# Criss-cross attention on one core: the largest |x| over the partitions, found by VectorE transposes where a GpSimd reduction stood

## The chip, the core and the metric

The kernel runs on one core of a Trainium2 chip. The metric is the device time of one execution in microseconds (us). The engines are named as in the profile: PE is TensorE (PEld its weight loads), DVE is VectorE, ACT is ScalarE, POOL is GpSimd, SP is SyncE, which here only issues DMAs. A name with a q, as POOLq, is the sequencer of that engine.

## The reference

For each of 16 images x (512 channels, 64 by 64 pixels), in float32:

```python
q = einsum('bchw,oc->bohw', x, Wq) + bq          # 64 channels
k = einsum('bchw,oc->bohw', x, Wk) + bk
v = einsum('bchw,oc->bohw', x, Wv) + bv          # 512 channels
e_h = einsum('bchw,bcgw->bhwg', q, k)            # keys of the same column, diagonal -> -1e30
e_w = einsum('bchw,bchu->bhwu', q, k)            # keys of the same row
att = softmax(concatenate([e_h, e_w], axis=3), axis=3)
out_h = einsum('bcgw,bhwg->bchw', v, att[..., :64])
out_w = einsum('bchu,bhwu->bchw', v, att[..., 64:])
return gamma[0] * (out_h + out_w) + x
```

## The kernel before

The images are taken one after the other, in a loop of two images a turn on every engine. The order of work on each engine is written out by hand, and semaphores tie the engines together. One image has these stages:

- **q and k.** x is kept in SBUF. Each pair of row blocks of x is split into a high part (ACT, line 539, counted by `hi_split`) and a low part, x minus the high part (`split_low`, line 311, on DVE or on POOL, counted by `lo_split` and `lo_split_pool`). PE forms every product in three matmuls, high times high, high times low and low times high (`products`, lines 413 to 415). The splits 0 to 17 are made here, and POOL also reorders q (`turn_q`, line 812).
- **The largest |x|.** DVE takes the largest |x| of each of 8 units (`amax_of_unit`, line 662, into `amax_u`), then of the 8 numbers of a partition (line 686, into `amax_p`). POOL waits for that with a small dummy addition (`tick`, line 799) and takes the maximum over the 128 partitions with `partition_all_reduce` (line 829, into `amax_all`). DVE turns `amax_all` into power-of-two scales (lines 688 to 698: `bound`, `expo`, `v_inv`, `v_mul`, `out_mul`), counted by `scale_step`.
- **Scores.** PE multiplies q and k (lines 467 and 468), 16 groups, and ACT copies each to SBUF (line 574, `s_row` and `s_col`).
- **v.** PE makes 32 tiles of v, twelve matmuls each. Tiles 0 and 1 are made early, in the stage of q and k; 2 to 31 come after the scores. ACT takes each tile out of PSUM as a scaled fp16 high part (line 598, which needs `v_mul`), and DVE takes out the low part (line 706). PE may be four tiles ahead of DVE. Beside it ACT makes the high parts of splits 18 to 30, two tiles of v to a split, and **all low parts of splits 18 to 30 are POOL's**. Tiles 2 to 5 use the splits 16 and 17, made before; tile 6 is the first that needs split 18, tile 8 split 19, tile 10 split 20. DVE computes the softmax statistics in between (lines 711 to 747): among them the mask of the diagonal (line 714), a maximum (718), transposes (648) and the subtractions of the maximum (728). ACT adds the bias to x (line 609).
- **Application.** PE applies the probabilities to v (lines 517 to 519), first by rows, then by columns, for which v comes back through DRAM (`v_ring`<-`v_dram`), and DVE adds the result to x (lines 756 and 766). The next image is loaded meanwhile, and the result is stored.

POOL's order around the change is: the last `turn_q`, the dummy addition, the reduction, and then the splits 18 to 30 in order. Which splits are POOL's is set here:

```python
def by_pool(s):
    return s >= SPLITS or s in POOL_QK
```

and this is what a split waits for, in `split_low` and `slot_free`: its own high part, and that the tiles that used its slot are done (for split 18: four tiles of v).

```python
eng.wait_ge(hi_split, b * ALL_SPLITS + s + 1)
...
eng.wait_ge(v_mm, b * HALF + 2 * j - 2)
```

A second, single `partition_all_reduce` (line 794) runs once before the first image, over the weights' norm; it is in both kernels.

Of the kernel before, what the change touches and what calls it, by code (L numbers as in the profile page):

```python
# [26 lines left out]
ALU = mybir.AluOpType  # L27
ACT = mybir.ActivationFunctionType
F32 = mybir.dt.float32
# [3 lines left out]
AX_X = mybir.AxisListType.X  # L33
RMAX = bass.bass_isa.ReduceOp.max

P = 128
# [6 lines left out]
def criss_cross(nc, x, wqk_t, bqk, wv_t, wv, bv, gamma, out):  # L43
# [6 lines left out]
    UNITS = 8  # L50
# [22 lines left out]
    TURN_LATE = 1  # L73
    EARLY_AMAX = 1
    STATS = 12
    PITCH = W + 2

    v_dram = nc.dram_tensor("v_dram", (H, PITCH, 2 * C), F16, kind="Internal").ap()

    with ExitStack() as ctx:  # L80
        def sb(name, shape, dt):
            return ctx.enter_context(nc.sbuf_tensor(name, shape, dt))

        def sem(name):
            return ctx.enter_context(nc.semaphore(name))
# [19 lines left out]
        l1p = sb("l1p", [P, 1], F32)  # L105
        l1_all = sb("l1_all", [P, 1], F32)
        amax_u = sb("amax_u", [P, UNITS], F32)
        amax_p = sb("amax_p", [P, 1], F32)
        amax_all = sb("amax_all", [P, 1], F32)
        bound = sb("bound", [P, 1], F32)  # L110
        expo = sb("expo", [P, 1], I32)
        v_mul = sb("v_mul", [P, 1], F32)
# [63 lines left out]
        consts = sem("consts")  # L176
# [17 lines left out]
        s_mm = sem("s_mm")  # L194
        s_out = sem("s_out")
        amax_step = sem("amax_step")
        amax_done = sem("amax_done")
        stat = sem("stat")
        scale_step = sem("scale_step")
        shifted = sem("shifted")  # L200
# [16 lines left out]
        def ap(base, dims):  # L217

            return bass.AP(base.tensor, base.offset, [base.ap[0], *[list(d) for d in dims]])
# [27 lines left out]
        def unit_pixels(part, i):  # L247
            return part[:, ROWS * P * i:ROWS * P * (i + 1)]
# [34 lines left out]
        def whole(g):  # L283

            return pt_first[:, g] if g < 2 else pt_whole[:, g % 2]
# [6 lines left out]
        def by_pool(s):  # L292
            return s >= SPLITS or s in POOL_QK
# [11 lines left out]
        def split_low(eng, b, m, s):  # L305

            eng.wait_ge(hi_split, b * ALL_SPLITS + s + 1)
            if s < SPLITS:
                eng.wait_ge(x_loaded[s // 2], b * 32 + 32)
            slot_free(eng, b, s)  # L310
            eng.tensor_tensor(by_row(slot("lo", s)), x_tiles(m, rows_of(s)), by_row(slot("hi", s)).bitcast(F32),  # L311
                              ALU.subtract).then_inc(lo_split_pool if by_pool(s) else lo_split, 1)
# [91 lines left out]
        @block.tensor  # L404
        def _(pe):
            pe.wait_ge(w_split, 4)
            pe.wait_ge(consts, 3)
            pe.wait_ge(ident_made, 1)

            def products(dst, chunks):  # L410
# [215 lines left out]
        @block.vector  # L626
        def _(dve):
            dve.memset(pt[:], 0.0).then_inc(consts, 1)
            dve.memset(neg_inf[:], NEG_INF).then_inc(consts, 1)
            dve.wait_ge(w_loaded, 16 * 3)  # L630
            dve.wait_ge(w_split, 2)
# [7 lines left out]
            dve.tensor_scalar(gsc[:], gamma_sb[:], 1.0 / P_SCALE, None, ALU.mult).then_inc(l1_step, 1)  # L639
            dve.wait_ge(l1_step, 4)  # L640
            dve.wait_ge(own_step, 4)
            dve.wait_ge(consts, 3)

            def swap(dst, src):

# [5 lines left out]
            def image(b, m):  # L651
# [4 lines left out]
                def step(n):  # L656

                    dve.wait_ge(stat, b * STATS + n)

                def amax_of_unit(i):  # L660
                    dve.wait_ge(x_loaded[i], b * 32 + 32)
                    dve.tensor_reduce(amax_u[:, i:i + 1], x_rows(m, ROWS * i, ROWS), mybir.AxisListType.XY, ALU.max,
                                      apply_absolute_value=True).then_inc(amax_step, 1)
# [3 lines left out]
                for i in range(UNITS):  # L667
# [5 lines left out]
                    for lo, dst, high in ((0, q_parts[64:128], q_parts[0:64]),  # L673
                                          (64, k_low[m][64:128], k_high[m][64:128])):
                        last = dve.scalar_tensor_tensor(
                            out=unit_pixels(dst, i), in0=ps[lo:lo + 64, QK_BANK + i % 2, :],
                            scalar=bqk_sb[lo:lo + 64, :], in1=unit_pixels(high, i).bitcast(F32),
                            op0=ALU.add, op1=ALU.subtract)
# [3 lines left out]

                for i in range(EARLY_AMAX, UNITS):
                    amax_of_unit(i)
                dve.wait_ge(amax_step, b * (UNITS + 1) + UNITS)
                dve.tensor_reduce(amax_p[:], amax_u[:], AX_X, ALU.max).then_inc(amax_step, 1)
                dve.wait_ge(amax_done, b + 1)
                dve.tensor_scalar(bound[:], amax_all[:], l1_all[:, 0:1], 2.0 ** -90, ALU.mult,
                                  ALU.max).then_inc(scale_step, 1)
                dve.wait_ge(scale_step, b * 4 + 1)  # L690
                dve.tensor_scalar(expo[:], bound[:].bitcast(I32), 0x7F800000, None,
# [77 lines left out]
            with dve.Fori(0, B, 2) as b:  # L769
                for m in range(2):  # L770
                    image(b + m, m)


        @block.gpsimd
        def _(pool):
            pool.memset(ident[:], 0.0).then_inc(ident_zero, 1)
            pool.memset(zero[:], 0.0).then_inc(ident_zero, 1)
            pool.memset(own[:], 0.0).then_inc(ident_zero, 1)

            for n, semaphore in enumerate(stored[0] + stored[1] + [stored[c][0] for c in range(2, CH)]):  # L780
                pool.memset(tick[:, n + 1:n + 2], 0.0).then_inc(semaphore, 16)
            pool.wait_ge(ident_zero, 3)
            pool.affine_select(out=ident[:], in_=ident[:], compare_op=ALU.not_equal, fill=1.0, base=0,
                               pattern=[[-1, P]], channel_multiplier=1).then_inc(ident_made, 1)
            pool.wait_ge(ident_made, 1)
            for q in range(4):
                if q:
                    pool.wait_ge(own_step, q)
                part = own[32 * q:32 * q + 32, :]
                pool.affine_select(out=part, in_=part, compare_op=ALU.not_equal, fill=1.0, base=q % 2,  # L790
                                   pattern=[[-1, 64]], channel_multiplier=2).then_inc(own_step, 1)
            pool.wait_ge(own_step, 4)
            pool.wait_ge(l1_step, 2)
            pool.partition_all_reduce(l1_all[:], l1p[:], P, RMAX).then_inc(l1_step, 1)

            def wait(semaphore, value, n):

                pool.wait_ge(semaphore, value)
                pool.tensor_tensor(tick[:, n:n + 1], zero[:], zero[:], ALU.add)

            def image(b, m):
                def turn_q(i):

                    pool.wait_ge(qk_lo, b * UNITS + i + 1)
                    if i == 0:
                        pool.wait_ge(stored[2][0], b * 64 + 16)
                    for a in range(2):
                        src = ap(q_parts[:, ROWS * P * i + W * a:ROWS * P * i + W * a + 1],
                                 [(P, ROWS), (HALF, 2), (1, HALF)]).bitcast(F32)
                        dst = ap(q_cols[m][:, 0, HALF * a + ROWS * i:HALF * a + ROWS * i + 1],  # L810
                                 [(1, ROWS), (64, 2), (P, HALF)])
                        last = pool.tensor_tensor(dst, src, ap(zero[:], [(0, ROWS), (0, 2), (0, HALF)]), ALU.add)
                    last.then_inc(q_turned, 1)

                def split_next(s):
                    if by_pool(s) and s < SPLITS + 2:
                        split_low(pool, b, m, s)

                for s in range(AHEAD):
                    split_next(s)  # L820
                for i in range(UNITS):
                    split_next(2 * i + AHEAD)
                    split_next(2 * i + AHEAD + 1)
                    if i >= TURN_LATE:
                        turn_q(i - TURN_LATE)
                for i in range(UNITS - TURN_LATE, UNITS):
                    turn_q(i)
                wait(amax_step, b * (UNITS + 1) + UNITS + 1, 0)
                pool.partition_all_reduce(amax_all[:], amax_p[:], P, RMAX).then_inc(amax_done, 1)
                for s in range(SPLITS + 2, ALL_SPLITS):  # L830
                    split_low(pool, b, m, s)

                for g in range(len(APPLY)):
                    if g == 0:

                        pool.wait_ge(lo_split_pool, (b + 1) * (ALL_SPLITS - DVE_SPLITS))
                    pool.wait_ge(pt_hi, b * len(APPLY) + g + 1)
                    pool.wait_ge(pt_out, b * len(APPLY) + g + 1)
                    for a in range(2):
                        half = slice(64 * a, 64 * a + 64)  # L840
                        high, low = (pt[half, g % 2, part, :, half] for part in range(2))
                        last = pool.tensor_tensor(low, whole(g)[half], high, ALU.subtract)  # L842
                    last.then_inc(pt_lo, 1)

            with pool.Fori(0, B, 2) as b:
                for m in range(2):
                    image(b + m, m)
# [28 lines left out]
```

## Time and profile before

| | us |
|---|---|
| median of 3 runs | 3641.4 |
| lowest and highest | 3631.74 and 3646.63 |
| the profiled execution's own time | 3636.92 |
| its span | 3635.1 |
| PE busy in it | 3124.2 (86%) |
| DVE busy | 2283.0 (63%) |
| ACT busy | 1952.8 (54%) |
| POOL busy | 1407.7 (39%) |

An image takes some 222 to 230 us. The busy time of an engine says how long it worked, not whether anything waited for it; that is read from the chain that ended last and from the waits. Times in a timeline are us from the start of the span, and a row there may merge several instructions ("x2"). What stands in brackets at a row's end is the time for which the engine stood idle before it, and what ended that; "issue" there means that the profile shows nothing that the engine waited for.

### The profile page before, as it was taken

The page shows a single profiled execution, that of the slowest core. Times are in us where ns is not written, and L with a number is a line of the kernel's source. Part 1 is how long each engine was busy: PE and PEld are TensorE (multiplying, and loading weights), DVE is VectorE, ACT ScalarE, POOL GpSimd, SP SyncE. Part 2 cuts the span into 40 slices and gives each one's busy share as a digit, 9 for nine tenths or more (in the row PEclk, how much of TensorE's full clock was granted, in tenths as well). Part 3 has the DMA queues.
Part 4 walks back from the last instruction along what each step waited for, and adds up shares of the span by engine and source line. Part 5 has one row for each costly group of instructions (what it writes and reads, how often), then busy time and mean ns, then how long its engine had stood idle before and what let it go on. Part 6 is the DMA issues. An engine that isn't in the chain of part 4 may idle for free.

```text
span 3635.1 us, 67569 instructions
## 1 busy us (share of the span) xinstructions
PE 3124.2 (86%) x24064; PEld 2678.0 (74%) x24064; DVE 2283.0 (63%) x2648; ACT 1952.8 (54%) x3347; POOL 1407.7 (39%) x903
## 2 busy tenths in 40 slices
PE   6988989898897988979879798897978979789796
PEld 5777777777777777777767777787777877778776
DVE  5566665766657656576565765657556575565755
ACT  4645556455564555645456454565545645456453
POOL 4434344333344333443334433344333443344432
PEclk9999999999999999999999999999999999999998
DMA  4392653927539275392743927448283482835736
GB/s 142 82 267 88 169 187 86 294 61 183 178 84 290 58 182 177 91 287 62 191 166 91 284 61 209 146 121 256 70 211 132 126 252 70 228 121 134 238 76 203
DMA packets 514379, 577.63 MB, mean 159 GB/s; under 512 B 37344, under 2 KB 431072, under 8 KB 514016
## 3 DMA queue, kind: packets, MB, share of 16 engines
q1 hardware_dynamic: 493536, 539.36, 51.4%
q10 hardware_dynamic: 20480, 33.57, 3.4%
q8 instruction: 210, 3.44, 0.4%
q14 instruction: 153, 1.25, 0.1%
HBM read 270.80 MB, written 268.44 MB: 148 GB/s over the span
## 4 chain that ended last, share of the span: by engine, by line
PE 64%; issue 9%; DMA 9%; DVE 6%; ACT 4%; POOL 4%; ACTq 2%; SPq 1%; DVEq 0%; POOLq 0%
PE ps L413 14%; PE ps L414 14%; PE ps L415 14%; DMA v_ring<-v_dram 8%; PE ps L467 6%; PE ps L468 5%; PE ps L517 4%; PE ps L519 4%; PE ps L518 4%; POOL split_lo L311 3%; DVE xs L756 2%; ACT split_hi L539 2%; ACTq L546 2%; DVE split_lo L311 1%; DVE more_lo L311 1%
## 5 line engine op out<-in xcount | busy, mean ns | idle before, releaser
L311 POOL TENSOR_TENSOR split_lo<-xs,split_hi 128x1024 fp32r<-128x1024 f32 x288 | 743.6, 2584 | 1227.7 <-ACT split_hi L539 958.3
L413 PE MATMUL ps<-wv_hi,split_hi 128*128 128x512 f32 x2048 | 829.2, 405 | 104.4 <-POOL split_lo L311 104.4
L706 DVE SCALAR_TENSOR_TENSOR v_rows<-ps,v_mul,v_rows 128x512 f16<-128x512 f32 x512 | 376.6, 748 | 723.9 <-ACT v_rows L598 721.9
L415 PE MATMUL ps<-wv_hi,split_lo 128*128 128x512 f32 x2048 | 825.9, 403 | 0.0
L414 PE MATMUL ps<-wv_lo,split_hi 128*128 128x512 f32 x2048 | 823.3, 402 | 0.0
L598 ACT ACTIVATE v_rows<-ps,v_mul 128x512 f16<-128x512 f32 x512 | 346.0, 682 | 543.6 <-PE ps L415 542.3
L539 ACT ACTIVATE split_hi<-xs 128x1024 fp32r<-128x1024 f32 x368 | 385.7, 1052 | 387.3 <-PE ps L415 296.0
L413 PEld LDWEIGHTS ps<-wv_hi,split_hi 128*128 128x128 f32 x2048 | 396.1, 193 | 211.9 <-issue 106.2
L517 PE MATMUL ps<-pt,v_ring 128*128 128x128 f16 x2048 | 383.2, 229 | 193.3 <-DMA v_ring<-v_dram 171.3
L766 DVE SCALAR_TENSOR_TENSOR xs<-ps,out_mul,xs 128x512 f32<-128x512 f32 x512 | 369.2, 775 | 256.6 <-PE ps L519 256.1
L414 PEld LDWEIGHTS ps<-wv_lo,split_hi 128*128 128x128 f32 x2048 | 395.6, 193 | 95.6
L415 PEld LDWEIGHTS ps<-wv_hi,split_lo 128*128 128x128 f32 x2048 | 393.4, 192 | 93.6
L842 POOL TENSOR_TENSOR pt<-pt_whole,pt 64x512 f16<-64x512 f32 x192 | 221.8, 1155 | 581.8 <-ACT pt_whole L589 576.2
L589 ACT ACTIVATE pt<-ps 64x256 f16<-64x256 f32 x512 | 193.0, 377 | 428.4 <-PE ps L478 423.9
L518 PE MATMUL ps<-pt,v_ring 128*128 128x128 f16 x2048 | 382.7, 229 | 0.0
L519 PE MATMUL ps<-pt,v_ring 128*128 128x128 f16 x2048 | 382.0, 229 | 0.0
L517 PEld LDWEIGHTS ps<-pt,v_ring 128*128 128x128 f16 x2048 | 211.3, 103 | 216.4 <-DMA v_ring<-v_dram 114.7
L756 DVE SCALAR_TENSOR_TENSOR xs<-ps,out_mul,xs 128x512 f32<-128x512 f32 x512 | 339.2, 742 | 33.8 <-PE ps L519 33.8
L517 PE MATMUL ps<-pt,v_rows 128*128 128x128 f16 x2048 | 348.2, 219 | 6.9 <-DVE xs L756 6.4
L519 PE MATMUL ps<-pt,v_rows 128*128 128x128 f16 x2048 | 347.7, 219 | 3.8 <-issue 3.8
L518 PE MATMUL ps<-pt,v_rows 128*128 128x128 f16 x2048 | 347.7, 219 | 0.2 <-issue 0.2
L609 ACT ACTIVATE xs<-xs,gbv 128x512 f32<-128x512 f32 x512 | 326.7, 711 | 0.0
(91 smaller groups left out, 6220.8 us busy)
## 6 DMA issues: line engine op xcount, KB each, us to landing
xs<-x_dram SPq DMA_DIRECT2D x256, 512.0 KB, 8.4
v_dram<-v_rows SPq DMA_DIRECT2D x1024, 128.0 KB, 2.4
v_ring<-v_dram SPq DMA_DIRECT2D x512, 256.0 KB, 6.4
out_dram<-xs SPq DMA_DIRECT2D x256, 512.0 KB, 6.5
k_high<-k_high ACTq DMA_DIRECT2D x128, 128.0 KB, 2.6
k_low<-k_low ACTq DMA_DIRECT2D x128, 128.0 KB, 3.0
wv_t_sb<-wv_t_dram SPq DMA_DIRECT2D x1, 1024.0 KB, 6.8
wv_sb<-wv_dram SPq DMA_DIRECT2D x1, 1024.0 KB, 9.5
```

The source lines that it names most:

```text
L311: eng.tensor_tensor(by_row(slot("lo", s)), x_tiles(m, rows_of(s)), by_row(slot("hi", s)).bitcast(F32), ALU.subtract).then_inc(lo_split_poo ...
L413: pe.matmul(dst, lh, rh, start=(c == 0), stop=False)
L414: pe.matmul(dst, lh, rl, start=False, stop=False)
L415: last = pe.matmul(dst, ll, rh, start=False, stop=(c == CH - 1))
L517: pe.matmul(dst, v_high_part, p_high, start=True, stop=False)
L518: pe.matmul(dst, v_high_part, p_low, start=False, stop=False)
L519: last = pe.matmul(dst, v_low_part, p_high, start=False, stop=True)
L539: act.activation(by_row(slot("hi", s)), x_tiles(m, rows_of(s)), ACT.Copy).then_inc(hi_split, 1)
L598: act.activation(v_tile(m, t)[:, :, 0:P], v_bank(t), ACT.Copy, scale=v_mul[:, 0:1]).then_inc(v_hi, 1)
L706: dve.scalar_tensor_tensor(out=v_tile(m, t)[:, :, P:2 * P], in0=v_bank(t), scalar=v_mul[:, 0:1], in1=v_tile(m, t)[:, :, 0:P], op0=ALU.mult ...
L756: dve.scalar_tensor_tensor(out=place, in0=sums, scalar=out_mul[:, 0:1], in1=place, op0=ALU.mult, op1=ALU.add).then_inc(added, 1)
L766: dve.scalar_tensor_tensor(out=place, in0=sums, scalar=out_mul[:, 0:1], in1=place, op0=ALU.mult, op1=ALU.add).then_inc(added, 1)
```

## The change

The dummy addition and the reduction on POOL go, with the semaphore `amax_done`. In their place DVE puts the 128 numbers of `amax_p` (now the first column of a zeroed 128x32 tile) with four 32x32 transposes into row 0 of a 32x128 tile, takes the maximum along the rows, spreads it over a 32x32 tile, and with four more transposes writes it to all 128 partitions. Each step waits for the one before it by `amax_step`, which now counts 13 steps an image. One `memset` comes in at the start.

```diff
@@ the tiles
-        amax_p = sb("amax_p", [P, 1], F32)
-        amax_all = sb("amax_all", [P, 1], F32)
+        amax_p = sb("amax_p", [P, 32], F32)
+        amax_lanes = sb("amax_lanes", [32, P], F32)
+        amax_top = sb("amax_top", [32, 1], F32)
+        amax_line = sb("amax_line", [32, 32], F32)
+        amax_all = sb("amax_all", [P, 32], F32)
@@ DVE, start
+            dve.memset(amax_p[:], 0.0).then_inc(consts, 1)
@@ DVE, each image
-                dve.wait_ge(amax_step, b * (UNITS + 1) + UNITS)
-                dve.tensor_reduce(amax_p[:], amax_u[:], AX_X, ALU.max).then_inc(amax_step, 1)
-                dve.wait_ge(amax_done, b + 1)
-                dve.tensor_scalar(bound[:], amax_all[:], l1_all[:, 0:1], 2.0 ** -90, ALU.mult,
+                dve.wait_ge(amax_step, b * AMAX_STEPS + UNITS)
+                dve.tensor_reduce(amax_p[:, 0:1], amax_u[:], AX_X, ALU.max).then_inc(amax_step, 1)
+                dve.wait_ge(amax_step, b * AMAX_STEPS + UNITS + 1)
+                for q in range(4):
+                    last = dve.transpose(amax_lanes[:, 32 * q:32 * q + 32], amax_p[32 * q:32 * q + 32, :])
+                last.then_inc(amax_step, 1)
+                dve.wait_ge(amax_step, b * AMAX_STEPS + UNITS + 2)
+                dve.tensor_reduce(amax_top[:], amax_lanes[:], AX_X, ALU.max).then_inc(amax_step, 1)
+                dve.wait_ge(amax_step, b * AMAX_STEPS + UNITS + 3)
+                dve.tensor_scalar(amax_line[:], amax_top[:].to_broadcast([32, 32]), 1.0, None,
+                                  ALU.mult).then_inc(amax_step, 1)
+                dve.wait_ge(amax_step, b * AMAX_STEPS + UNITS + 4)
+                for q in range(4):
+                    last = dve.transpose(amax_all[32 * q:32 * q + 32, :], amax_line[:])
+                last.then_inc(amax_step, 1)
+                dve.wait_ge(amax_step, b * AMAX_STEPS + UNITS + 5)
+                dve.tensor_scalar(bound[:], amax_all[:, 0:1], l1_all[:, 0:1], 2.0 ** -90, ALU.mult,
                                   ALU.max).then_inc(scale_step, 1)
@@ POOL, each image
-                wait(amax_step, b * (UNITS + 1) + UNITS + 1, 0)
-                pool.partition_all_reduce(amax_all[:], amax_p[:], P, RMAX).then_inc(amax_done, 1)
                 for s in range(SPLITS + 2, ALL_SPLITS):
                     split_low(pool, b, m, s)
```

(`AMAX_STEPS` is `UNITS + 5`, which is 13; PE and DVE wait at the start for 4 `consts` where they waited for 3.)

On POOL the piece between the last reordering of q (line 812, `q_cols`) and the splits 18 and 19 (line 311) reads before:

```order
L812 TENSOR_TENSOR q_cols<-q_parts,zero 128x4x2x32 x2
L798 ISA
L799 TENSOR_TENSOR tick<-zero 128x1
L829 ISA
L829 ISA amax_all<-amax_p 128x1
L307 REGISTER_ALU
L326 REGISTER_ALU
L311 ISA
L311 TENSOR_TENSOR split_lo<-xs,split_hi 128x1024
```

and with the change, where the same lines have the numbers 829, 310, 329 and 314:

```order
L829 TENSOR_TENSOR q_cols<-q_parts,zero 128x4x2x32 x2
L310 REGISTER_ALU
L329 REGISTER_ALU
L314 TENSOR_TENSOR split_lo<-xs,split_hi 128x1024
L310 REGISTER_ALU
```

Nothing stands between the reordering of q and split 18 any more.

On DVE the piece from the maximum of a partition to `bound` reads before:

```order
L685 ISA
L686 TENSOR_REDUCE amax_p<-amax_u 128x1
L687 REGISTER_ALU
L688 TENSOR_SCALAR bound<-amax_all,l_all 128x1
L690 ISA
```

and with the change:

```order
L689 ISA
L690 TENSOR_REDUCE amax_p<-amax_u 128x1
L691 REGISTER_ALU
L693 STREAM_TRANSPOSE amax_lanes<-amax_p 32x32 x4
L695 REGISTER_ALU
L696 TENSOR_REDUCE amax_top<-amax_lanes 32x1
L697 REGISTER_ALU
L698 TENSOR_SCALAR amax_line<-amax_top 32x32
L700 REGISTER_ALU
L702 STREAM_TRANSPOSE amax_all<-amax_line 32x32 x4
L704 REGISTER_ALU
L705 TENSOR_SCALAR bound<-amax_all,l_all 128x1
```

Ten instructions in four steps stand where the wait for POOL was; everything else on DVE keeps its order.

## Rows read from the trace of the kernel before

**Rows 1.** The page: the chain that ended last, by line.

```profile
PE ps L413 14%; PE ps L414 14%; PE ps L415 14%; DMA v_ring<-v_dram 8%; PE ps L467 6%; PE ps L468 5%; PE ps L517 4%; PE ps L519 4%; PE ps L518 4%; POOL split_lo L311 3%; DVE xs L756 2%; ACT split_hi L539 2%; ACTq L546 2%; DVE split_lo L311 1%; DVE more_lo L311 1%
```

**Rows 2.** The page: costliest groups; busy us, mean ns, idle before and what ended it.

```profile
L413 PE MATMUL ps<-wv_hi,split_hi 128*128 128x512 f32 x2048 | 829.2, 405 | 104.4 <-POOL split_lo L311 104.4
```

**Rows 3.** Waits of the whole span: us in total, times, longest.

```profile
POOL split_lo L311 <- issue: 269.5, 17, 17.2
```

**Rows 4.** Timeline of POOL, first image: start us, us, instruction, idle before.

```profile
85.75 0.19 POOL L799 TENSOR_TENSOR tick<-zero 128x1 f32<-128x1 f32 x1 [12.85 <-DVE amax_p L686]
91.72 0.38 POOL L829 PARTITION_ALL_REDUCE amax_all<-amax_p  x1 [5.77 <-issue]
108.11 4.67 POOL L311 TENSOR_TENSOR split_lo<-xs,split_hi 128x1024 fp32r<-128x1024 f32 x2 [16.02 <-issue]
119.92 4.12 POOL L311 TENSOR_TENSOR split_lo<-xs,split_hi 128x1024 fp32r<-128x1024 f32 x1 [7.14 <-ACT split_hi L539]
```

**Rows 5.** Timeline of ACT, first image.

```profile
93.73 0.77 ACT L574 ACTIVATE s_col<-ps 64x256 f32<-64x256 f32 x2 [1.46 <-PE ps L468]
...
99.91 1.05 ACT L539 ACTIVATE split_hi<-xs 128x1024 fp32r<-128x1024 f32 x1
...
104.93 0.69 ACT L598 ACTIVATE v_rows<-ps,v_mul 128x512 f16<-128x512 f32 x1 [0.94 <-PE ps L415]
...
115.33 0.69 ACT L598 ACTIVATE v_rows<-ps,v_mul 128x512 f16<-128x512 f32 x1 [8.78 <-PE ps L415]
118.13 0.69 ACT L598 ACTIVATE v_rows<-ps,v_mul 128x512 f16<-128x512 f32 x1 [2.11 <-PE ps L415]
```

**Rows 6.** Line 326 on POOL's sequencer: ns min/median/max, first and last start.

```profile
L326 POOLq ALU_OP  x208: 32/32/32, 101.0 to 3546.4; - x104
```

**Rows 7.** Timeline of PE, first image.

```profile
110.58 0.79 PE L413 MATMUL ps<-wv_hi,split_hi 128*128 128x512 f32 x1 [5.69 <-POOL split_lo L311]
...
124.18 0.50 PE L413 MATMUL ps<-wv_hi,split_hi 128*128 128x512 f32 x1 [0.48 <-POOL split_lo L311]
```

**Rows 8.** Windows: length, busy us (count) of PE PEld DVE ACT POOL, PEclk, DMA share, GB/s.

```profile
104.90:110.60 5.70, 0.02 (x1) 0.03 (x1) 4.81 (x8) 1.63 (x2) 2.48 (x2) 0.72 0.37 92
110.60:114.40 3.80, 3.80 (x9) 3.02 (x10) 0.74 (x4) 0.00 (x0) 2.19 (x1) 0.52 0.00 0
```

**Rows 9.** Timeline of ACT, ninth image and last image.

```profile
1904.25 0.69 ACT L598 ACTIVATE v_rows<-ps,v_mul 128x512 f16<-128x512 f32 x1 [0.94 <-PE ps L415]
...
1919.29 0.69 ACT L598 ACTIVATE v_rows<-ps,v_mul 128x512 f16<-128x512 f32 x1 [2.24 <-PE ps L415]
...
3474.72 0.69 ACT L598 ACTIVATE v_rows<-ps,v_mul 128x512 f16<-128x512 f32 x1 [0.94 <-PE ps L415]
...
3487.55 0.69 ACT L598 ACTIVATE v_rows<-ps,v_mul 128x512 f16<-128x512 f32 x1 [2.12 <-PE ps L415]
```

**Rows 10.** Timeline of DVE, first image.

```profile
85.52 0.16 DVE L686 TENSOR_REDUCE amax_p<-amax_u 128x1 f32<-128x8 f32 x1
92.13 0.21 DVE L688 TENSOR_SCALAR bound<-amax_all,l_all 128x1 f32<-128x1 f32 x1 [6.46 <-POOL amax_all L829]
...
100.71 2.55 DVE L714 COPY_PREDICATED_SCALAR s_col<-own,neg_inf 128x2048 f32 x1
...
106.31 2.27 DVE L718 TENSOR_REDUCE m_col<-s_col 128x32 f32<-128x2048 f32 x1
108.62 0.85 DVE L648 STREAM_TRANSPOSE t_row<-m_col 32x32 f32<-32x32 f32 x4
...
119.52 2.28 DVE L728 TENSOR_TENSOR s_row<-s_row,mj_row 128x2048 f32<-128x2048 f32 x1
```

**Rows 11.** Groups by line, DVE: busy us, mean ns, idle before.

```profile
L741 DVE TENSOR_SCALAR mj_row<-r_row 128x32 f32<-128x32 f32 x16 | 2.9, 180 | 0.6
```

**Rows 12.** Windows of the later v stage and the column application, first image.

```profile
114.40:182.00 67.60, 67.12 (x292) 53.74 (x291) 34.10 (x40) 47.16 (x70) 32.23 (x13) 1.00 0.34 86
...
205.00:249.00 44.00, 31.10 (x474) 29.43 (x473) 27.69 (x40) 15.99 (x36) 13.95 (x10) 0.88 0.96 251
```

More of the change, by code:

```diff
@@ L75, in criss_cross @@
     STATS = 12
+    AMAX_STEPS = UNITS + 5
     PITCH = W + 2
@@ L196, in criss_cross @@
         amax_step = sem("amax_step")
-        amax_done = sem("amax_done")
         stat = sem("stat")
@@ L406, in _ @@
             pe.wait_ge(w_split, 4)
-            pe.wait_ge(consts, 3)
+            pe.wait_ge(consts, 4)
             pe.wait_ge(ident_made, 1)
@@ L641, in _ @@
             dve.wait_ge(own_step, 4)
-            dve.wait_ge(consts, 3)
+            dve.wait_ge(consts, 4)
             def swap(dst, src):
```

## The prediction

> **What bounds the kernel now.** I began with the chain that ended last. PE's lines lead it; two things in it are not PE's work, the loads of `v_ring` and POOL's split at line 311, with 3% of the span [rows 1]. The groups say whom that split holds up: PE stood idle for 104.4 us ahead of the first matmuls of tiles of v, all of it put down to POOL's `split_lo` [rows 2]. The waits name no engine for POOL's lateness: 269.5 us over 17 waits, up to 17.2 us each, stand as "issue" [rows 3]. One such wait is ahead of the first image; the other 16 are one an image. So I read one image in time.
>
> POOL's reduction runs from 91.72 us and shows 0.38 us, but POOL's next instruction, split 18, starts at 108.11 after 16.02 us of "issue" [rows 4]. Its inputs had been ready: ACT finished the high part at 99.91 + 1.05 = 100.96 [rows 5], and POOL's sequencer had passed the wait for it at 101.0 [rows 6]. Split 18 was issued then, and started 7.1 us later. Ahead of the reduction the same thing is seen once: 5.77 us of "issue" between the dummy addition and it [rows 4]. Nothing like it is seen without a custom operation: split 20 starts at 119.92, 0.15 us after its high part at 118.72 + 1.05, and its wait of 7.14 us is put down to ACT [rows 4]. I take it that POOL must be set up again for an ordinary instruction after the custom one, that this takes 7 us, and that it begins only when the ordinary instruction comes.
>
> Split 18 is what tile 6 of v needs. PE has tile 5 done at about 104.89, and starts tile 6 at 110.58, 5.69 us later [rows 7]. In that pause the clock falls: the mean granted clock is 0.72 in it and 0.52 in the 3.8 us after (of the two levels, 1.2 and 2.4 GHz, nearly all at the lower), so that 9 matmuls take those 3.8 us [rows 8].
>
> **What the change is worth, part by part.**
>
> *The pause.* ACT takes the tiles out as PE ends them, so its rows time PE. Tile 6 comes at 115.33 and tile 7 at 118.13, a pace of 2.80 us a tile; from tile 5 at 104.93 to tile 7 at 118.13 are 13.20 us where two tiles need 5.60, so the first image loses 7.60 us, pause and low clock together [rows 5]. The ninth image loses 1919.29 - 1904.25 - 5.60 = 9.44 and the last 3487.55 - 3474.72 - 5.60 = 7.23, the largest and the smallest [rows 9]. Done so for all 16 images the sum is 133.6 us, 8.35 an image. The group [rows 2] checks it: the plain idle time is 104.4 less 16 small waits of 0.48 us that come later (split 20 [rows 7]), 96.7 us; the other 37 us are the low clock.
>
> *What is late next.* With POOL free, split 18 could start at 101.1 and, at half of 4.67 us [rows 4], end at 103.4, ahead of 104.9. But then it meets the mask at line 714, on DVE from 100.71 to 103.26 [rows 10]; the two never meet in this trace. The bounds are the two kinds of meeting that it does show. Beside line 728, a DVE operation with two SBUF inputs from 119.52 to 121.80, split 20 takes 4.12 us and not 2.34, so it ends 2.24 us after DVE's operation: it was shut out until then [rows 4, 10]. Beside the transposes at 108.62 splits 18 and 19 take 2.34 us each, as always [rows 4, 10], so the lower bound is nothing. The mask operation reads two SBUF tensors by its row, `own` and `neg_inf`, which is nearest to line 728: I take the full exclusion. Split 18 then ends at 103.26 + 2.24 = 105.50 and PE starts some 0.13 us after that, at 105.63, where its own pace would have it start at about 104.72 (tile 5's end at 104.89, less the overlap of matmuls). That gives back 0.9 us an image, 14.4 us in all. A wait of 0.48 us brings no low clock: the stretch that holds it is at 1.00 [rows 7, 12]; I take the same of 0.9. The Trainium skill states the rule behind that row (SBUF — State Buffer, "Who interferes with whom"): a DVE instruction with two SBUF inputs contends with a GpSimd instruction that reads SBUF, and the first to start keeps the shared port to its end. By the rule the sum has the 14.4 us; without it, it has not.
>
> *The splits behind it.* Split 19's high part is ready at 106.56, its low part at 109.0, and PE wants it at 105.6 + 5.6 = 111.2. Split 20 depends on tile 7, ACT, line 728 and POOL in that order, all of which move with PE, so its small wait of 0.48 us stays. If POOL instead got in ahead of line 728 there, about 0.6 us an image would be gained; that goes into the range.
>
> *DVE's new chain.* It begins at 85.68 [rows 10]. Eight transposes are two sets of four at 0.85 us (line 648), 1.70; the maximum over 128 columns lies between the 0.16 us for 8 and the 2.27 us for 2048, near the former, 0.29 [rows 10]; the spread over 32x32 is like line 741's 0.18 us [rows 11]; five dependent starts at some 0.05 us, from the gap between the end of line 718 and the transposes [rows 10], are 0.3. So `bound` starts after 2.5 us, at 88.2, where it now starts at 92.13 after 6.46 us of waiting [rows 10]. Nothing is gained by that: ACT wants `v_mul` only when its last score copy is done, 93.73 + 0.77 = 94.50 [rows 5], and DVE's next work is behind ACT. The 35 us of new DVE work lie in time in which DVE waited; if that cover were gone they would cost 2.5 us an image. Behind the new waits on DVE only the scales and the low parts of v are queued, and for those ACT is the later.
>
> *POOL.* The dummy addition and the reduction free 0.57 us and 5.77 us of waiting an image, and all of it is idle time afterwards. The extra `memset` at the start is ahead of DVE's wait for the weights: nothing.
>
> **Sum.** 3636.9 (the profiled execution) - 133.6 + 14.4 = **3517.7 us**. The median of the three runs is 4.5 us above the profiled one and they spread over 15 us, so I put the time at 3518 and keep the 4.5 in the upper end.
>
> **Rivals.**
>
> 1. *The mask doesn't shut POOL out.* Everything as above without the 14.4 us: 3503. For it: the row names the operation a "scalar" form, so that `neg_inf` may not be a second stream. Against it: its two SBUF operands.
> 2. *The short wait is enough for the clock.* If 0.9 us of pause brings the low clock as 5.7 us do, at the first image's 7.60 - 5.69 = 1.9 us, 16 x 1.7 = 27 us more go: 3545. Against it: the clock at 1.00 [rows 12].
> 3. *The time is given back in the column stage.* DMA is at 0.96 there and PE's clock at 0.88 [rows 12]. If transfers from before held it up, PE would come 7.5 us early to wait for them; with half given back, 3517.7 + 60 = 3578. Against it: in the v stage DMA is at 0.34, so there is no queue of transfers to be early for.
> 4. *The lateness isn't the reduction's.* If POOL starts split 18 late for another reason, the change frees only waits that nobody feels: 3637. Against it: 16 late starts in 16 images, all behind the reduction, none elsewhere.
> 5. *Slower: DVE's chain becomes the wait.* From 85.68 it has 8.8 us until ACT wants the scales at 94.50; each us beyond delays the v stage of each image, 16 us in all. With the pause gone (7.45 us net), the kernel is slower than before only from 8.8 + 7.45 = 16.3 us on; at 17 us it would be 3648. That is nearly seven times my 2.5 us for ten small instructions that have their like in the trace. The Trainium skill speaks for this side (GPSIMD Engine Reference, "Engine selection"): a reduction along the partitions is to be done on GPSIMD and not on VectorE. The transposes' row of 0.85 us for four is what speaks against it here.
>
> The same page ("Instruction dispatch") gives about 6 us for the first call to a freshly loaded GPSIMD kernel; the 5.77 us ahead of the reduction agree. By that sentence alone the cost would lie ahead of the reduction, where it is hidden, and the time would be rival 4's; the trace puts 7.1 us behind it as well, and those PE feels.
>
> **How the numbers follow.** The forecast has a chance of 0.50, rival 1 0.30, rival 2 0.07, rival 3 0.06, rival 4 0.05, rival 5 0.02. The range takes the forecast and rivals 1 and 2: downwards 3503 less 16 x 0.6 = 10 and a little, 3490; upwards 3545 plus the median's 4.5, 3550. That leaves out 0.13. About 0.5% (18 us) is what a measurement of this kernel can tell from no change. All but rivals 4 and 5 are faster by far more: faster 0.93, within 0.5% 0.05, slower 0.02.
>
> **What would show it.** After the change POOL's first split of a v stage should start within 0.2 us of its high part, with no wait under "issue"; the 104.4 us ahead of line 413's tiles should fall to 16 x (0.7 + 0.48), about 19 us (8 by rival 1); that split should take about 4.4 us (2.3 by rival 1); the clock should stay at 1.00 from tile 5 to tile 8; DVE's `bound` should start some 2.5 us after `amax_p`, and ACT should not wait for it. The forecast is wrong if POOL starts late still, or if the wait for `v_ring` grows by what PE gained.

## The result and the profile after

The change takes the median from 3639.95 us to 3557.84 us (four runs each): a ratio of 0.9775, with a 95% interval of 0.9755 to 0.9796. The forecast was 3518, with a range of 3490 to 3550: the direction was right, the gain of 82 us is two thirds of the 119 us forecast, and the time lies 8 us above the range.

The profiled execution took 3557.6 us, 79.3 less than that of before. On its timeline POOL's pause is gone. These are POOL's rows in the first image (line 314 is line 311 of before):

```profile
101.54 2.43 POOL L314 TENSOR_TENSOR split_lo<-xs,split_hi 128x1024 fp32r<-128x1024 f32 x1 [28.20 <-ACT split_hi L542]
107.14 2.40 POOL L314 TENSOR_TENSOR split_lo<-xs,split_hi 128x1024 fp32r<-128x1024 f32 x1 [3.17 <-ACT split_hi L542]
112.74 4.26 POOL L314 TENSOR_TENSOR split_lo<-xs,split_hi 128x1024 fp32r<-128x1024 f32 x1 [3.20 <-ACT split_hi L542]
```

and ACT's, which time PE's tiles:

```profile
100.33 1.05 ACT L542 ACTIVATE split_hi<-xs 128x1024 fp32r<-128x1024 f32 x1
...
105.35 0.69 ACT L601 ACTIVATE v_rows<-ps,v_mul 128x512 f16<-128x512 f32 x1 [0.94 <-PE ps L418]
...
108.15 0.69 ACT L601 ACTIVATE v_rows<-ps,v_mul 128x512 f16<-128x512 f32 x1 [1.17 <-PE ps L418]
110.95 0.69 ACT L601 ACTIVATE v_rows<-ps,v_mul 128x512 f16<-128x512 f32 x1 [2.11 <-PE ps L418]
```

Split 18 starts 0.16 us after its high part (100.33 + 1.05), where it had started 7.1 us after [rows 4, 5]. From tile 5 to tile 7 are 5.60 us, the plain pace, where there had been 13.20. The window in which the clock had been low [rows 8] is at 1.00, with 18 matmuls in place of 9:

```profile
110.60:114.40 3.80, 3.80 (x18) 3.07 (x17) 3.66 (x5) 3.45 (x6) 1.66 (x1) 1.00 0.28 62
```

DVE's new chain, in the same image:

```profile
85.92 0.16 DVE L690 TENSOR_REDUCE amax_p<-amax_u 128x1 f32<-128x8 f32 x1
86.11 0.85 DVE L693 STREAM_TRANSPOSE amax_lanes<-amax_p 32x32 f32<-32x32 f32 x4
87.00 0.28 DVE L696 TENSOR_REDUCE amax_top<-amax_lanes 32x1 f32<-32x128 f32 x1
87.31 0.17 DVE L698 TENSOR_SCALAR amax_line<-amax_top 32x32 f32<-32x32 f32 x1
87.52 0.87 DVE L702 STREAM_TRANSPOSE amax_all<-amax_line 32x32 f32<-32x32 f32 x4
88.42 0.22 DVE L705 TENSOR_SCALAR bound<-amax_all,l_all 128x1 f32<-128x1 f32 x1
```

From the end of line 690 (86.08) to `bound` are 2.34 us, forecast 2.5; ACT does not wait for it.

So far the pause went as the prediction has it, but for split 18, which takes 2.43 us and not the 4.4 us forecast. What else it missed shows in the groups and the DMA issues, on lines that have nothing to do with the change (lines 416 and 520 are 413 and 517 of before):

```profile
L416 PE MATMUL ps<-wv_hi,split_hi 128*128 128x512 f32 x2048 | 821.0, 401 | 14.0 <-POOL split_lo L314 11.6
...
L520 PE MATMUL ps<-pt,v_ring 128*128 128x128 f16 x2048 | 389.6, 231 | 228.6 <-DMA v_ring<-v_dram 206.6
```

PE's idle time before the tiles of v fell from 104.4 us [rows 2] to 14.0, but its wait for `v_ring` grew. Before, that row was:

```profile
L517 PE MATMUL ps<-pt,v_ring 128*128 128x128 f16 x2048 | 383.2, 229 | 193.3 <-DMA v_ring<-v_dram 171.3
```

For the whole execution I took from PE's timeline the first matmul of each stage of each image and added up the stages over the 16 images (worked out, in us):

| stage | before | after | difference |
|---|---|---|---|
| q and k | 610.4 | 612.4 | +2.0 |
| scores | 433.8 | 433.7 | -0.1 |
| v | 1504.1 | 1377.5 | -126.6 |
| application by rows | 394.6 | 393.8 | -0.8 |
| application by columns | 664.7 | 710.1 | +45.4 |

With 0.9 us more before the first matmul the differences are the 79 us. The stage of v gave nearly what was forecast of it (133.6), and the column stage took 45 us back. The DMA issues of before, with KB and median us to landing:

```profile
xs<-x_dram SPq DMA_DIRECT2D x256, 512.0 KB, 8.4
v_dram<-v_rows SPq DMA_DIRECT2D x1024, 128.0 KB, 2.4
v_ring<-v_dram SPq DMA_DIRECT2D x512, 256.0 KB, 6.4
...
wv_sb<-wv_dram SPq DMA_DIRECT2D x1, 1024.0 KB, 9.5
```

and after:

```profile
xs<-x_dram SPq DMA_DIRECT2D x256, 512.0 KB, 9.3
v_dram<-v_rows SPq DMA_DIRECT2D x1024, 128.0 KB, 2.4
v_ring<-v_dram SPq DMA_DIRECT2D x512, 256.0 KB, 6.8
...
wv_sb<-wv_dram SPq DMA_DIRECT2D x1, 1024.0 KB, 10.3
```

The last row looked like the clue: `wv_sb` is loaded once, before the first image, so no earlier PE can have slowed it. The time that the packets of the main DMA queue (q1 in the page) took, as a share of the 16 DMA engines' span, rose from 51.4% to 56.2%, for the same 493536 packets and 539.36 MB. The span is 2% shorter, so the share alone overstates it; share times span (worked out) is 1868 us before and 1998 us after, 7% more. Of the 45 us of the column stage 35 are the longer wait in the rows above.

### The profile page after: what moved, and what is told of

Same layout as the page of the kernel before. It is cut to its first block, busy times and chain, and to the rows that moved or that the text cites. A ratio compares the mean times of both kernels' runs of the same rounds, so it can differ in the third digit from the quotient of the medians.

```text
span 3555.8 us, 67682 instructions
## 1 busy us (share of the span) xinstructions
PE 3097.6 (87%) x24064; PEld 2662.2 (75%) x24064; DVE 2305.2 (65%) x2809; ACT 1952.7 (55%) x3347; POOL 1414.2 (40%) x871
## 3 DMA queue, kind: packets, MB, share of 16 engines
q1 hardware_dynamic: 493536, 539.36, 56.2%
## 4 chain that ended last, share of the span: by engine, by line
PE 63%; DMA 11%; issue 8%; DVE 8%; ACT 3%; POOL 3%; SPq 2%; ACTq 2%; DVEq 0%; POOLq 0%
PE ps L416 13%; PE ps L417 13%; PE ps L418 12%; DMA v_ring<-v_dram 9%; PE ps L470 6%; PE ps L471 5%; PE ps L520 4%; PE ps L522 4%; PE ps L521 4%; POOL split_lo L314 2%; DVE xs L773 2%; ACTq L549 2%; ACT split_hi L542 1%; DVE split_lo L314 1%; DMA out_dram<-xs 1%
## 5 line engine op out<-in xcount | busy, mean ns | idle before, releaser
L314 POOL TENSOR_TENSOR split_lo<-xs,split_hi 128x1024 fp32r<-128x1024 f32 x288 | 758.4, 2633 | 1401.3 <-ACT split_hi L542 1394.0
L416 PE MATMUL ps<-wv_hi,split_hi 128*128 128x512 f32 x2048 | 821.0, 401 | 14.0 <-POOL split_lo L314 11.6
L418 PE MATMUL ps<-wv_hi,split_lo 128*128 128x512 f32 x2048 | 807.3, 394 | 0.0
L520 PE MATMUL ps<-pt,v_ring 128*128 128x128 f16 x2048 | 389.6, 231 | 228.6 <-DMA v_ring<-v_dram 206.6
L416 PEld LDWEIGHTS ps<-wv_hi,split_hi 128*128 128x128 f32 x2048 | 387.8, 189 | 117.0 <-DVE v_rows L723 23.1
L418 PEld LDWEIGHTS ps<-wv_hi,split_lo 128*128 128x128 f32 x2048 | 385.2, 188 | 97.9
L417 PEld LDWEIGHTS ps<-wv_lo,split_hi 128*128 128x128 f32 x2048 | 387.6, 189 | 84.3
L521 PE MATMUL ps<-pt,v_ring 128*128 128x128 f16 x2048 | 389.2, 231 | 0.0
L522 PE MATMUL ps<-pt,v_ring 128*128 128x128 f16 x2048 | 388.5, 231 | 0.0
## 6 DMA issues: line engine op xcount, KB each, us to landing
wv_sb<-wv_dram SPq DMA_DIRECT2D x1, 1024.0 KB, 10.3
```

Of the source, the lines that this page charges most:

```text
L416: pe.matmul(dst, lh, rh, start=(c == 0), stop=False)
L417: pe.matmul(dst, lh, rl, start=False, stop=False)
L418: last = pe.matmul(dst, ll, rh, start=False, stop=(c == CH - 1))
L520: pe.matmul(dst, v_high_part, p_high, start=True, stop=False)
L521: pe.matmul(dst, v_high_part, p_low, start=False, stop=False)
L522: last = pe.matmul(dst, v_low_part, p_high, start=False, stop=True)
```

## The experiments

Three theories stood for the slower transfers. *Address*: the change makes five small tiles larger or new, 96 + 512 + 32 + 128 + 96 = 864 bytes a partition (in units of 32), and as the tiles are laid out in the order of their allocation, `split_hi`, `v_ring`, x, `v_rows`, k and the weights as they are loaded (`wv_sb`) all move by 864 bytes. In the kernel before these all begin at multiples of 256. *Chip*: the second profile comes from a slower chip or moment. *Early*: rival 3 of the prediction. The expectations speak first of a boundary of 64 bytes, which proved to be the wrong one. Each ratio below is to the kernel before as measured beside that run, with medians of 3636.3 to 3638.2 us (that of the change to 3639.95). The stages are those of the profiled execution; in two kernels of one program they can differ by several us without any cause in the edit, as the next run shows.

**The kernel before, once more** (no edit).

> The kernel before, unchanged, for a second profile on this chip. After the change the stage of v is 126.6 us shorter in all, as forecast, but the column stage is 45 us longer, and all DMA transfers are slower, already those of the start (wv_sb lands after 10.3 us where it took 9.5). Theory address: the new tiles move every tile allocated behind them by 864 bytes, off a 64-byte boundary, and DMA to and from such addresses is slower. Theory chip: the profile of the change comes from a slower chip or moment. Theory early: PE comes earlier and waits for transfers that are as long as before. Address and early: as the profile of before, wv_sb 9.5 us, x 8.4 us and v_ring 6.4 us to landing, 3637 us. Chip: here too x 9.3 us and v_ring 6.8 us.

Measured 3636.1 us, x 8.5 us and `v_ring` 6.5 us to landing, `wv_sb` 8.5 us, column stage 669.9 us. Against *chip*. The column stage is 5 us longer than in the first profile of the same kernel, so differences of that size say nothing. (The single load of `wv_sb` differs by 1 us between two runs of the same kernel, so that row pointed the right way but proves little.)

**The kernel before with its tiles moved as the change moves them.**

```diff
         bound = sb("bound", [P, 1], F32)
+        pad = sb("pad", [P, 216], F32)
```

> The kernel before with one unused tile of 864 bytes a partition, so that all tiles behind it lie where the change puts them. Theory address: slower than before by what the column stage lost, 40 to 60 us, 3680 to 3700 us; x 9.3 us and v_ring 6.8 us to landing, wv_sb 10.3 us. Theories chip and early: no difference from before (3637 us), landings as in the second run of before.

Measured 3681.9 us against 3637.1, a ratio of 1.0135 (1.0113 to 1.0157). The time is within what was expected, though `wv_sb` took 9.7 us and not 10.3. The column stage takes 707.7 us in all, 43 more than in the first profile of the kernel before and 38 more than in the second; the stage of v takes 1500.6, as before. Its transfers:

```profile
xs<-x_dram SPq DMA_DIRECT2D x256, 512.0 KB, 9.2
v_dram<-v_rows SPq DMA_DIRECT2D x1024, 128.0 KB, 2.5
v_ring<-v_dram SPq DMA_DIRECT2D x512, 256.0 KB, 6.7
```

One unused tile costs the kernel before what the change lost. *Address* holds; *early* falls, since here PE is no earlier.

**The changed kernel with its tiles moved back onto a boundary**, by an unused tile of 32, 96, 160 or 416 bytes in the same place (`[P, 8]`, `[P, 24]`, `[P, 40]`, `[P, 104]`).

> The changed kernel with 32 bytes of padding, so that the shift is 896 bytes and all large tiles lie on a 64-byte boundary again. Theory address, if 64 bytes is the boundary that matters: 3558 less some 45 us, 3505 to 3520 us, with x 8.4 us and v_ring 6.4 us to landing. Theories chip and early: 3558 us as without it.

> The changed kernel with 160 bytes of padding, so that the shift is 1024 bytes and every address has the same remainder by 512 as before. Theory address: 3505 to 3520 us; if it is faster than the padding of 32 bytes, a larger boundary than 64 bytes matters too. Theories chip and early: 3558 us.

> The changed kernel with 96 bytes of padding: a shift of 960 bytes, so that x and v_ring lie on 64 bytes but not on 128. The shift of 896 (on 128, not on 256) gave 3522 us with slow transfers (x 9.3 us, column stage 707 us in all) and a faster PE in the stage of v (1349 us in all where other shifts give 1374); 1024 gave 3507 us with fast transfers (x 8.6 us, 666 us) and the usual PE. Theory 256: transfers are fast only on 256 bytes; here x 9.3 us and a column stage of some 707 us, so 3522 us if PE is fast here too and 3548 if not. Theory size of the remainder: slower than at 896.

> The changed kernel with a shift of 1280 bytes: x and v_ring now lie on 512 bytes, where before and at a shift of 1024 they lay on 256 only. Theory 256: 3507 us, x 8.6 us. If 512 is the boundary that counts: faster transfers than in any run so far, a column stage under 650 us and 3490 us or less.

| shift, bytes | remainder by 256 | median us | ratio to before (95%) | x, v_ring to landing, us | v stage | column stage |
|---|---|---|---|---|---|---|
| 864 (the change) | 96 | 3557.8 | 0.9775 (0.9755 to 0.9796) | 9.3, 6.8 | 1377.5 | 710.1 |
| 896 | 128 | 3522.3 | 0.9680 (0.9655 to 0.9705) | 9.3, 6.7 | 1348.8 | 707.1 |
| 960 | 192 | 3558.9 | 0.9783 (0.9755 to 0.9811) | 9.4, 6.9 | 1372.5 | 715.7 |
| 1024 | 0 | 3506.7 | 0.9646 (0.9625 to 0.9668) | 8.6, 6.5 | 1373.8 | 665.8 |
| 1280 | 0 | 3508.4 | 0.9637 (0.9612 to 0.9663) | 8.5, 6.5 | 1373.9 | 669.1 |

The column stage is short in the two kernels at a multiple of 256 bytes and long at each of the other three (in every kernel here with x and `v_ring` at a multiple it lies between 659.8 and 680.3 us); a multiple of 512 (the last line) adds nothing. The time of q1, share times span, says the same: 1869 and 1871 us at the two multiples, 1993 to 2081 at the other three. So the boundary is 256 bytes. The Trainium skill has this rule (DMA: Bandwidth & Descriptors, "How a descriptor splits into AXI transactions"): a transaction must start at a multiple of 256 bytes, so a descriptor that does not begin on one fetches bytes it does not use. The runs agree as to the boundary; what bytes are fetched, none of them shows. At a shift of 896 the time came near what was expected (3522.3 for 3505 to 3520), but for another reason: the transfers stayed slow, and PE was faster in the stage of v. At 960 it was 11 us above the higher of its two expected times.

**Which transfers count.** The first kernel leaves `v_ring` and the scores at 864 and moves what is behind them to 1024; the second has `v_ring` at 1024 and x, `v_rows` and k at 1056.

```diff
         more_lo, s_col = shared(("more_lo", [P, 2, 2, CH, P], F32R), ("s_col", [P, HALF, 64], F32))
+        pad = sb("pad", [P, 40], F32)
```

```diff
         bound = sb("bound", [P, 1], F32)
+        pad = sb("pad", [P, 40], F32)
...
         more_lo, s_col = shared(("more_lo", [P, 2, 2, CH, P], F32R), ("s_col", [P, HALF, 64], F32))
+        pad_xs = sb("pad_xs", [P, 8], F32)
```

> The changed kernel with v_ring (and the scores) left at the shift of 864 bytes and x, v_rows, k at a shift of 1024. If DMA into v_ring at a bad address is what lengthens the column stage: 3545 to 3558 us, v_ring 6.8 us to landing and x 8.6. If the transfers of x are what counts: 3507 us.

> The reverse: v_ring at a shift of 1024 bytes, x, v_rows and k at 1056, which is 32 bytes off. If the transfers of x into a bad address are what lengthens the column stage: 3545 to 3558 us, x 9.3 us to landing. If those of v_ring are: 3507 us.

Measured 3513.2 us (0.9666, 0.9646 to 0.9685) with `v_ring` off, and 3536.4 us (0.9740, 0.9713 to 0.9766) with x and the rest off; the column stages are 671.6 and 690.8 us (the latter from the fastest of its four executions, 3525.6 us). Against the kernel with both in place (0.9646, 0.9625 to 0.9668) the first costs 0.2%, which the intervals don't tell from nothing; the second costs 0.9%, and both together, the change itself, 1.3%. The time of q1 goes the same way: 1869 us with both in place, 1883 with `v_ring` off, 1952 with x off, 1998 with both off. So it is mostly x and what lies with it, though PE's wait stands under `v_ring`: the loads of the next x share the DMA engines with `v_ring` in that stage. Whether the two parts add up to the whole these runs can't say, as x is off by 32 bytes in the second kernel and by 96 in the change, and the rest is within the intervals.

**Does the reduction alone make the pause?** The changed kernel at 1024 with the wait (a helper that makes the dummy addition) and the reduction put back on POOL, their result unused. Two small tiles that keep the shift at 1024, `spare` and `pad`, are left out here.

```diff
+                wait(amax_step, b * AMAX_STEPS + UNITS + 1, 0)
+                pool.partition_all_reduce(spare[:], amax_p[:, 0:1], P, RMAX)
                 for s in range(SPLITS + 2, ALL_SPLITS):
```

> The changed kernel at good addresses (all large tiles moved by 1024 bytes, 3507 us), with the dummy addition and the reduction put back on POOL, their result unused; DVE finds the maximum as in the change. If the reduction alone makes the pause: 3507 + 134 = 3641 us, split 18 at 108 us. If something else of the change removed it (DVE's earlier scales): 3507 us.

Measured 3640.8 us, 134.0 more than without, and POOL's timeline is like that of before; split 18 starts 8.1 us after its high part, which was ready at 101.66:

```profile
92.71 0.38 POOL L848 PARTITION_ALL_REDUCE spare<-amax_p  x1 [6.05 <-issue]
109.78 4.66 POOL L316 TENSOR_TENSOR split_lo<-xs,split_hi 128x1024 fp32r<-128x1024 f32 x2 [16.70 <-issue]
```

**When does the set-up begin?** The kernel before, with its reduction, and one more instruction.

```diff
                 pool.partition_all_reduce(amax_all[:], amax_p[:], P, RMAX).then_inc(amax_done, 1)
+                pool.tensor_tensor(tick[:, 12:13], zero[:], zero[:], ALU.add)
```

> The kernel before with its reduction on POOL, and one dummy addition of 128x1 right behind it. Theory on demand: the 7 us are a set-up that begins when the first ordinary instruction comes; the dummy takes them from 92 to 99 us while POOL has nothing to do, split 18 starts at 101.1 us, and the kernel gains all that the pause cost: 3637 - 133.6 = 3503 us. Rival: POOL is blocked for some 16 us after a reduction whatever comes; split 18 stays at 108 us and the time at 3637 us.

Measured 3501.2 us, a ratio of 0.9640 (0.9619 to 0.9661): the kernel before gains 135 us by one added instruction. POOL's timeline:

```profile
90.61 0.38 POOL L829 PARTITION_ALL_REDUCE amax_all<-amax_p  x1 [5.80 <-issue]
97.98 0.18 POOL L830 TENSOR_TENSOR tick<-zero 128x1 f32<-128x1 f32 x1 [6.99 <-issue]
100.02 2.42 POOL L311 TENSOR_TENSOR split_lo<-xs,split_hi 128x1024 fp32r<-128x1024 f32 x1 [1.86 <-ACT split_hi L539]
```

The first ordinary instruction behind the reduction takes 6.99 us to start (6.64 to 7.57 over the 16 images); here it comes while POOL has nothing else to do. The kernel's ratio is that of the change at a shift of 1024 (0.9646): with the set-up out of the way, taking the reduction off POOL gains nothing more that these runs can show.

**Why PE was faster at 896.** `split_hi` at 896 (with `pt_whole`, which shares its place, and the small tiles of scales and statistics ahead of it, none of which PE reads), everything behind it at 1024; and the kernel with the dummy instruction, with `split_hi` moved by 128 and the rest by 256.

```diff
         bound = sb("bound", [P, 1], F32)
+        pad = sb("pad", [P, 8], F32)
...
         pt_whole, split_hi = shared(("pt_whole", [P, 2, SET, 64], F32), ("split_hi", [P, 2, 2, CH, P], F32R))
+        pad_rest = sb("pad_rest", [P, 32], F32)
```

(In the second, `pad` is `[P, 32]`.)

> The changed kernel with split_hi alone at the shift of 896 bytes and all behind it at 1024. If the place of split_hi, which PE reads in every matmul of v, is what made PE faster at 896: stage of v 1349 us and column stage 666 us, 3482 us. If it was the place of another tile: 3507 us.

> The kernel before with its reduction on POOL and the dummy addition behind it (3501 us), split_hi moved by 128 bytes and all behind it by 256. If the place of split_hi counts: 3501 - 25 = 3476 us. If not: 3501 us.

The first measured 3481.9 us (0.9565, 0.9540 to 0.9590), with a stage of v of 1349.6 and a column stage of 675.5 us. It is the fastest kernel here, 76 us below the change, and what was expected (3482). Its tiles 6 and 7 in ACT's timeline, 2.72 us apart and not 2.80:

```profile
106.81 0.69 ACT L603 ACTIVATE v_rows<-ps,v_mul 128x512 f16<-128x512 f32 x1 [1.08 <-PE ps L420]
109.53 0.69 ACT L603 ACTIVATE v_rows<-ps,v_mul 128x512 f16<-128x512 f32 x1 [2.03 <-PE ps L420]
```

The second measured 3493.0 us (3477.0 to 3494.3), a ratio of 0.9586 (0.9552 to 0.9619), where 3476 was expected. That is 8 us better than without by the medians and 20 by the ratios, not 25. Its stage of v fell by 16.6 us to 1355.7, and its column stage is 671.7 us against 659.8. The row of its matmuls that begin a tile of v:

```profile
L415 PE MATMUL ps<-wv_hi,split_hi 128*128 128x512 f32 x2048 | 808.0, 395 | 22.5 <-POOL split_lo L313 14.7
```

and the same row of the kernel without the move:

```profile
L413 PE MATMUL ps<-wv_hi,split_hi 128*128 128x512 f32 x2048 | 813.1, 397 | 9.8 <-POOL split_lo L311 9.8
```

The pace is there: from start to start the matmuls of v take 227 ns (median, worked out from PE's timeline) in the three kernels with `split_hi` at 128 bytes past a multiple of 256, and 233 ns in every other kernel here. What the second kernel lacks is lost in waits, 22.5 us ahead of its tiles where there were 9.8. The place of `split_hi` is thus shown to set PE's pace. Why it does stays open; `split_lo`, `wv_hi` and `wv_lo` lie at 128 bytes past a multiple in every kernel here, so no run tells whether that remainder counts or that it is the same for all. Where the second kernel's longer waits come from stays open too.

## Why the prediction was wrong, point by point

- **The pause** (7.1 us behind the reduction, a lower clock after it): right, in cause and in size. 133.6 us were forecast; the stage of v lost 126.6, or 130.3 at a shift of 1024, and putting the reduction back costs 134.0. That the set-up begins only when an ordinary instruction comes was inferred from two rows [rows 4, 6]; the dummy instruction shows it.
- **The mask shuts POOL out** (14.4 us given back): wrong; rival 1 held. Split 18 runs from 101.54 to 103.97 beside the mask from 101.14 to 103.80, and takes 2.43 us, not 4.4:

```profile
101.14 2.66 DVE L731 COPY_PREDICATED_SCALAR s_col<-own,neg_inf 128x2048 f32 x1
```

  The mask itself took 2.66 us against 2.55 [rows 10]. I took the two tiles in its row for two streams like those of line 728; it does not contend as that line does, in any of the 16 images (2.42 to 2.44 us for split 18). The rule that the prediction takes from the Trainium skill (SBUF — State Buffer, "Who interferes with whom"), that a DVE instruction with two SBUF inputs contends with a GpSimd instruction that reads SBUF, would, read by the tiles of the mask's row, have POOL shut out; the measured 2.43 us go against that reading. With this term at nothing the sum is 3503, and the kernel at 1024 measured 3506.7.
- **The small wait for split 20** stays, as forecast: split 20 takes 4.26 us beside line 745 (728 of before), and PE waits 0.61 us where it waited 0.48. In every second image it waits 0.83, so the waits for POOL are 11.6 us in all and not 7.7; with 2.4 us of waits for DVE in the same row they make most of the 7.0 us by which the stage of v fell short.
- **DVE's chain**: 2.34 us for 2.5, hidden, as forecast.
- **The step that failed** is the term for the transfers, which the sum put at nothing without giving a reason: it is silent on the tiles. The part on the change counts instructions, waits and one `memset`, and takes every transfer at its duration of before. But the diff also resizes tiles; that moves every tile behind them by 864 bytes, off the multiples of 256, and it made the DMA-bound column stage 45 us longer. Rival 3 had the place right and the cause wrong: it let PE come early to transfers of unchanged length, and spoke against itself with the v stage's DMA share of 0.34 [rows 12]. That argument held; the transfers themselves were slower, which no rival had. 3503.3 + 45.4, and the v stage's shortfall of 7.0 with 2.0 in q and k, is 3557.7, where the profiled execution took 3557.6.
- The two errors had opposite signs, so the forecast missed by 40 us where the tiles alone are 51 (3557.8 against 3506.7). That it missed by no more was luck.

## What to carry to other kernels

`partition_all_reduce` on GpSimd costs twice here: some 6 us ahead of it (5.77) and some 7 us at the next ordinary instruction (7.1 and 6.99), and neither stands in its own row. What is queued behind it pays, unless a dummy instruction is put there while the engine is idle; that one line gained 135 us and moved no tile. Whether other custom operations do the same, no run here shows. When a change adds or resizes a tile, look at the address of every tile allocated behind it before counting instructions: a stage bound by DMA lost 45 us to a shift of 864 bytes, and one of 160 bytes more gave it back. And when lines change their time that the edit doesn't touch, pad the kernel before in the same way: that one run separates the layout from the edit.

## What the runs showed of the hardware that was not expected

- Transfers into SBUF tiles off a 256-byte multiple, by 96, 128 or 192 bytes: x lands after 9.2 to 9.4 us and not 8.4 to 8.6, `v_ring` after 6.7 to 6.9 and not 6.4 to 6.5. The time of the main queue is 1993 to 2081 us and not 1864 to 1876.
- PE's pace in fp32 matmuls of 512 columns depends on where `split_hi` lies: 2.72 us a tile of twelve at 128 bytes past a multiple of 256 (227 ns from one matmul to the next), 2.80 at a multiple (233 ns); nothing is gained with `split_hi` at 96 (1377.5 us for the stage of v) or at 192 (1372.5), against 1349 at 128.
- A predicated copy on VectorE (`COPY_PREDICATED_SCALAR`, 128x2048) runs beside a GpSimd `TENSOR_TENSOR` without shutting it out (2.43 us), where a VectorE `TENSOR_TENSOR` with both inputs in SBUF does (4.26 us).
- The first ordinary instruction on GpSimd behind `partition_all_reduce` starts 6.99 us after the reduction's end where it is an addition of 128x1 queued right behind it, and 7.1 us after it was issued where it is a split that came 9 us later.
